# A two-layer block: the first layer's state kept as 64x64 blocks, and the last heads divided on chip

**Trace summary.** The page is one execution under the profiler, slowest core; times in us unless marked ns, Lnnn a source line. Parts: engine busy times, 40 slices in busy tenths (PEclk is TensorE's granted clock), DMA queues, the critical chain, the costliest instruction groups (busy, mean ns, idle before and its releaser), DMA issues.

```text
span 1028.7 us, 16635 instructions
## 1 busy us (share of the span) xinstructions
PE 929.5 (90%) x6216; PEld 651.3 (63%) x6216; DVE 832.1 (81%) x1276; ACT 557.7 (54%) x826; POOL 626.5 (61%) x575
## 2 busy tenths in 40 slices
PE   2688899999999789779999999999999999999993
PEld 1456678778787667755565566656656666566552
DVE  7778999998998752678888888888897888878882
ACT  3334555555555436254666565657656666666560
POOL 5464666666666300195966696678668766866690
PEclk9989999999999989989999999999999999999997
DMA  8000000000000030220110122011111111121010
GB/s 223 16 1 1 2 1 1 2 1 1 2 2 2 1 82 2 82 72 6 55 59 13 52 69 70 19 42 60 62 30 53 60 45 29 60 71 34 30 41 26
DMA packets 25006, 38.13 MB, mean 37 GB/s; under 512 B 9336, under 2 KB 15500, under 8 KB 22880
## 3 DMA queue, kind: packets, MB, share of 16 engines
q1 hardware_dynamic: 23296, 34.81, 11.2%
q10 hardware_dynamic: 1632, 2.27, 0.7%
HBM read 28.29 MB, written 1.44 MB: 29 GB/s over the span
## 4 chain that ended last, share of the span: by engine, by line
PE 54%; POOL 18%; DVE 13%; issue 8%; ACT 5%; DMA 1%; SPq 1%; POOLq 0%; ACTq 0%; DVEq 0%
POOL hdl L1090 10%; PE bank L1117 9%; PE bank L1119 7%; PE bank L1118 7%; PE quad L1158 5%; PE bank L1379 5%; POOL hdh L1088 4%; PE bank L1268 3%; PE quad L1243 3%; ACT ex L626 2%; PE quad L1152 2%; PE quad L1420 2%; PE quad L1315 1%; PE bank L1208 1%; PE bank L1350 1%
## 5 line engine op out<-in xcount | busy, mean ns | idle before, releaser
L933 DVE TENSOR_REDUCE mx<-quad 128x4 f32<-128x2048 f32 x64 | 146.3, 2286 | 40.1 <-PE quad L1410 40.0
L1088 POOL CAST hdh<-xn 128x512 fp32r<-128x512 f32 x96 | 66.3, 690 | 143.7 <-ACT xn L611 143.7
L626 ACT ACTIVATE ex<-quad 128x2048 f32<-128x2048 f32 x64 | 120.6, 1884 | 50.1 <-PE quad L1420 49.9
L1090 POOL TENSOR_TENSOR hdl<-hd,hdh 128x512 fp32r<-128x512 f32 x96 | 129.7, 1351 | 7.7
L1090 POOL TENSOR_TENSOR hdl<-xn,hdh 128x512 fp32r<-128x512 f32 x96 | 128.8, 1341 | 7.7
L611 ACT ACTIVATE hd<-bank,b1c 128x512 f32<-128x512 f32 x128 | 88.1, 688 | 64.0 <-POOL hdl L1090 33.5
L1117 PE MATMUL bank<-hdh,W2h 128*128 128x512 f32 x256 | 111.3, 435 | 2.7 <-DVE hdl L943 2.7
L611 ACT ACTIVATE xn<-bank,b1c 128x512 f32<-128x512 f32 x128 | 87.9, 687 | 34.3 <-POOL hdl L1090 19.5
L1119 PE MATMUL bank<-hdl,W2h 128*128 128x512 f32 x256 | 101.0, 395 | 0.0
L1118 PE MATMUL bank<-hdh,W2l 128*128 128x512 f32 x256 | 100.7, 393 | 0.0
L1117 PE MATMUL bank<-cH,W1h 128*128 128x512 f32 x192 | 81.2, 423 | 0.7 <-DVE cL L960 0.7
(11 more groups left out here) (295 smaller groups left out, 2275.4 us busy)
## 6 DMA issues: line engine op xcount, KB each, us to landing
cwB<-gate_rows SPq DMA_DIRECT2D x16, 1024.0 KB, 4.7
kx<-kqh SPq DMA_DIRECT2D x32, 64.0 KB, 2.1
qx<-kqh SPq DMA_DIRECT2D x32, 64.0 KB, 2.1
ex<-in_L_ffn_W SPq DMA_DIRECT2D x1, 1024.0 KB, 5.4
kx<-kql SPq DMA_DIRECT2D x16, 64.0 KB, 2.1
qx<-kql SPq DMA_DIRECT2D x16, 64.0 KB, 2.1
num<-ob SPq DMA_DIRECT2D x16, 64.0 KB
rec<-rec_rows SPq DMA_DIRECT2D x32, 32.0 KB, 2.1
```

The lines of the kernel that those rows point to most:

```text
L626: act.activation(ex[:, t % 2, :, :], quad[:, :, :], ACT.Exp, scale=float(AD) ** -0.5).then_inc(ROUND["exps_ready"], 1)
L933: dve.tensor_reduce(mx[:, t, :], quad[:, :, :], AX_X, ALU.max, negate=True).then_inc(ROUND["score_max"], 1)
L1088: pool.tensor_copy(hdh[:, m % RING, :], tile(n)).then_inc(ROUND["pool_split"], 1)
L1090: pool.tensor_tensor(hdl[:, m % RING, :], tile(n), hdh[:, m % RING, :], ALU.subtract).then_inc(ROUND["pool_split"], 1)
```

**Timings so far.**

- median of 3 runs: 1027.67 us
- profiled execution, its own time: 1030.62 us
- its span in the trace: 1028.7 us
- TensorE busy: 929.5 us (90%)
- VectorE busy: 832.1 us (81%)
- GpSimd busy: 626.5 us (61%)
- ScalarE busy: 557.7 us (54%)
- mean granted TensorE clock: 0.977

**Computes.**

```python
# first layer, 16 heads of 64, chunks of 64 tokens, state W (64x64) and bias bb per sequence and head
def step(carry, inp):
    W, bb = carry
    xq_c, xk_c, xv_c = inp
    lr = sigmoid(einsum('bhkc,hcd->bhkd', xk_c, theta) + tb)
    eta = token_eta * (lr / HD)
    Z1 = xk_c @ W + bb
    x_hat = (Z1 - mean(Z1)) / std(Z1)
    gxh = (g * x_hat + be - (xv_c - xk_c)) * g
    grad_x = (HD * gxh - gxh.sum(-1) - x_hat * (gxh * x_hat).sum(-1)) / (HD * std)
    Wn, bn = W - einsum('bhkc,bhkd->bhcd', eta * xk_c, grad_x), bb - (eta * grad_x).sum(-2)
    Zq = xq_c @ Wn + bn
    return (Wn, bn), xq_c + g * (Zq - mean(Zq)) / std(Zq) + be
# second layer, 16 heads of 8, T = 512, and R = 4 rounds of a mixture of E = 4 experts
num = einsum('bhts,bhsd->bhtd', e, v); den = e.sum(-1) + EPS      # e = exp(s - max)
att = (num / den).reshape(B, T, 128) @ Wo.T + bo
hmid = gelu(einsum('nh,ehf->enf', cur, W1) + b1); cur = cur + gated sum of (hmid @ W2 + b2)
```

**Change tried.** The state is stored without its zero blocks, 64x64 for each head, and both its products and its update are issued as 64x64x64 matmuls, twice as many of half the width. Keys' and queries' products share two PSUM banks, one for even and one for odd heads. Two scalings by 1/64 on VectorE are gone: the factor sits in weights and in one fused operation. The order of the steps' parts changes on every engine. In the last round the inverses of the heads known so far are spread while the round runs; the last four heads are turned on TensorE, divided by VectorE, turned back and copied to `aT` by ScalarE. Cut to its core:

```diff
-        Wbd = sb("Wbd", [P, B, NP, P])
+        Wst = sb("Wst", [P, B, NP, HD])
...
-        zb, zqb, db_, misc = quad[:, 2, :], quad[:, 3, :], bank[6], bank[7]
+        z_of = quad[:, 2:4, 0:256].rearrange("p h (a c) -> p a h c", a=4)
+        zq_of = quad[:, 2:4, 256:512].rearrange("p h (a c) -> p a h c", a=4)
+        by_pair = lambda t: t.rearrange("p (a h c) -> p a h c", a=4, h=2)
+        db_, misc = bank[6], bank[7]
...
-                    dve.tensor_tensor(g3(xh[:, u, :]), g3(zb), per(sm[:, u, 2, :]), ALU.mult).then_inc(CHUNK["xhat_ready"], 1)
+                    dve.tensor_tensor(by_pair(xh[:, u, :]), z_of, per_pair(sm[:, u, 2, :]), ALU.mult).then_inc(CHUNK["xhat_ready"], 1)
+
+            def rate_of(s):
+                if s in LIVE:
+                    u = s % 4
                     hf, g = u // 2, u % 2
+                    dve.wait_ge(CHUNK["z_rdev"], s + 1)
...
+            def sum_gx(s):
+                if s in LIVE:
+                    u = s % 4
                     dve.wait_ge(CHUNK["gx_ready"], s + 1)
                     dve.tensor_reduce(sm[:, u, 4, :], g3(gx[:, u, :]), AX_X, ALU.add).then_inc(CHUNK["gx_sum"], 1)
-                    dve.wait_ge(CHUNK["gx_sum"], 2 * s + 1)
-                    dve.tensor_scalar(sm[:, u, 0, :], sm[:, u, 4, :], 1.0 / HD, None, ALU.mult).then_inc(CHUNK["gx_sum"], 1)
-                    dve.wait_ge(CHUNK["gx_sum"], 2 * s + 2)
-                    dve.tensor_tensor(g3(gw[:, u, :]), g3(gx[:, u, :]), per(sm[:, u, 0, :]), ALU.subtract).then_inc(CHUNK["gx_centred"], 1)
+
+            def centre(s):
+                if s in LIVE:
+                    u = s % 4
+                    dve.wait_ge(CHUNK["gx_sum"], s + 1)
+                    dve.scalar_tensor_tensor(out=g3(gw[:, u, :]), in0=g3(gx[:, u, :]), scalar=float(HD), in1=per(sm[:, u, 4, :]), op0=ALU.mult, op1=ALU.subtract).then_inc(CHUNK["gx_centred"], 1)
 
             def sum_gx_xhat(s):
                 if s in LIVE:
                     u = s % 4
                     dve.wait_ge(CHUNK["gx_xhat"], s + 1)
-                    dve.tensor_reduce(sm[:, u, 6, :], g3(t1[:, u, :]), AX_X, ALU.add).then_inc(CHUNK["gx_xhat_sum"], 1)
-                    dve.wait_ge(CHUNK["gx_xhat_sum"], 2 * s + 1)
-                    dve.tensor_scalar(sm[:, u, 5, :], sm[:, u, 6, :], 1.0 / HD, None, ALU.mult).then_inc(CHUNK["gx_xhat_sum"], 1)
+                    dve.tensor_reduce(sm[:, u, 5, :], g3(t1[:, u, :]), AX_X, ALU.add).then_inc(CHUNK["gx_xhat_sum"], 1)
...
-                    for hh in range(2):
-                        r = slice(64 * hh, 64 * hh + 64)
-                        st_ = Wbd[r, 2 * g:2 * g + 2, 4 * hf:4 * hf + 4, r]
-                        last = dve.tensor_tensor(st_, st_, dwb[r, :, :].rearrange("p k (a c) -> p k a c", a=4)[:, :, :, r], ALU.subtract)
-                    last.then_inc(CHUNK["state_updated"], 1)
+                    st_ = Wst[:, 2 * g:2 * g + 2, 4 * hf:4 * hf + 4, :]
+                    dve.tensor_tensor(st_, st_, dwb[:, :, 0:256].rearrange("p k (a c) -> p k a c", a=4), ALU.subtract).then_inc(CHUNK["state_updated"], 1)
...
-                sum_squares(s), sum_squares_q(s), rdev(s)
+                centre(s - 1), sum_squares(s), sum_squares_q(s), rdev(s), xhat(s), rdev_q(s)
                 if s % 2:
                     bias_low((s - 3) // 2)
-                xhat(s), rdev_q(s), normed(s), gradient(s), sum_gx_xhat(s), update(s - 2)
+                normed(s), rate_of(s - 1), gradient(s), update(s - 2), sum_gx(s), sum_gx_xhat(s)
                 if s == 0:
...
-                part(s - 1), less(s - 1), rated(s - 1), scaled(s), gx_xhat(s)
+                scaled(s), gx_xhat(s), rated(s - 1), part(s), less(s)
...
+            def bias_rows(s):
+                if s < 4 * NC + 4:
+                    if s >= 4:
+                        pe.wait_ge(CHUNK["bias_split"], s // 2 - 1)
+                    if s:
+                        pe.wait_ge(CHUNK["xhat_ready"], min(s, 4 * NC))
+                    if s > 4:
+                        pe.wait_ge(CHUNK["normed_ready"], s - 4)
+                    r = slice(32 * (s % 4), 32 * (s % 4) + 4)
+                    rows = Bhl[r, :].rearrange("p (a h c) -> p h a c", a=4, h=2)
+                    for h in range(2):
+                        pe.matmul(quad[:, 2 + h, :].rearrange("p (q a c) -> p q a c", q=2, a=4), pair[r, :], rows[:, h].unsqueeze(1).broadcast_to([4, 2, 4, HD]),
+                                  start=True, stop=False, skip_group_check=True)
+
+            def product(s, T, q):
                 hf, g = s % 4 // 2, s % 2
                 for a in range(4):
-                    for k in range(2):
-                        last = pe.matmul(to[64 * k:64 * k + 64, a * P:(a + 1) * P], T[:, 4 * hf + a, 2 * g + k, :], Wbd[:, 2 * g + k, 4 * hf + a, :],
-                                         start=False, stop=True, skip_group_check=True)
+                    for h in range(2):
+                        for k in range(2):
+                            heads, toks, cols = slice(64 * h, 64 * h + 64), slice(64 * k, 64 * k + 64), slice(256 * q + 64 * a, 256 * q + 64 * a + 64)
+                            last = pe.matmul(quad[toks, 2 + h, cols], T[heads, 4 * hf + a, 2 * g + k, :], Wst[heads, 2 * g + k, 4 * hf + a, :],
+                                             start=False, stop=True, skip_group_check=True)
                 return last
...
-                        for k in range(2):
-                            r, c = slice(64 * k, 64 * k + 64), slice(a * P, (a + 1) * P)
-                            last = pe.matmul(dwb[:, k, c], XK[r, s % 4, c], gw[r, s % 4, c], start=True, stop=True, skip_group_check=True)
+                        for h in range(2):
+                            for k in range(2):
+                                toks, c = slice(64 * k, 64 * k + 64), slice(a * P + 64 * h, a * P + 64 * h + 64)
+                                last = pe.matmul(dwb[64 * h:64 * h + 64, k, 64 * a:64 * a + 64], XK[toks, s % 4, c], gw[toks, s % 4, c],
+                                                 start=True, stop=True, skip_group_check=True)
...
-                if s:
-                    target(s)
-                turn(s - 2), bias_rows(s), XK_(s), state(s)
-                if s == 0:
-                    target(s)
-                keys(s), att(s - 2), dW(s - 2), queries(s)
-                if s % 2 == 0:
-                    bias(s // 2 - 1)
+                XK_(s), bias_rows(s), state_q(s), state(s), target(s)
+                if s % 2:
+                    bias((s - 3) // 2)
+                queries(s), att(s - 2), keys(s), dW(s - 2), turn(s - 1)
...
+                if R == B * R1 - 1:
+                    sums(B - 1)
...
-            gather(B * R1 - 1)
-            sums(B - 1)
-            inverses(B - 1)
...
+                    link(dve.memset(an[:, :, 0:96], 0.0))
+                    invert(B - 1)
...
+            dve.wait_ge(ROUND["last_turned"], 1)
+            o4 = bank[7][:, :].rearrange("p (t h d c) -> p t h d c", t=NT, h=QH, c=4)
+            link(dve.tensor_scalar(dn4[:, 0, :, :], o4[:, :, :, 0, 1], 1e-8, None, ALU.add))
+            link(dve.reciprocal(dn4[:, 1, :, :], dn4[:, 0, :, :]))
+            dve.tensor_tensor(an[:, :, 96:P].rearrange("p t (h d) -> p t h d", d=AD), o4[:, :, :, :, 0],
+                              dn4[:, 1, :, :].unsqueeze(3).broadcast_to([P, NT, QH, AD]), ALU.mult).then_inc(ROUND["last_turned"], 1)
...
+            act.wait_ge(ROUND["last_turned"], 3)
+            act.wait_ge(ROUND["heads_divided"], 2 * B)
+            act.activation(aT[96:P, :], bank[7][96:P, :], ACT.Copy).then_inc(ROUND["last_turned"], 1)
...
+            pe.wait_ge(ROUND["heads_taken"], B * R1)
+            for t in range(NT):
+                last = pe.transpose(bank[7][:, t * P:(t + 1) * P], ob[:, t * P:(t + 1) * P], ident)
+            last.then_inc(ROUND["last_turned"], 1)
+            pe.wait_ge(ROUND["last_turned"], 2)
+            for t in range(NT):
+                last = pe.transpose(bank[7][:, t * P:(t + 1) * P], an[:, t, :], ident)
+            last.then_inc(ROUND["last_turned"], 1)
+            pe.wait_ge(ROUND["last_turned"], 4)
```

More of the change, by code:

```diff
@@ L228, in build @@
         rec = sb("rec", [P, S])
+        an = sb("an", [P, NT, P])
+        dn4 = sb("dn4", [P, 2, NT, QH])
         aT = sb("aT", [P, S])
@@ L251, in build @@
             "score_max", "maxima_split", "maxima_turned", "q_ready", "turned_ready", "exps_ready", "hidden_ready",
-            "gelu_ready", "outputs_ready", "expert_scaled", "cur_added", "values_summed", "heads_taken", "heads_gathered", "sums_moved", "inverses_spread", "heads_divided",
+            "gelu_ready", "outputs_ready", "expert_scaled", "cur_added", "values_summed", "heads_taken", "heads_gathered", "sums_moved", "inverses_spread", "heads_divided", "last_turned",
             "logits_ready", "logits_taken", "logits_shifted", "gate_tanh", "gates_ready", "gates_turned", "gates_taken", "gates_stored",
@@ L267, in build @@
```

(117 more changed lines are left out.)

**Predicted.** TensorE was taken to set the pace over most of the recurrence. The kernel before, less recurrence start and end, plus TensorE's products and update, less kernel's end: 1027.7 - 3 + 1 - 11.3 = 1014.4 us, range 1003 to 1025.

**After the run.** The kernel now needs 5.2% less time.

The changed kernel takes 974.78 us (median of 4 runs, 973.86 to 975.86) against 1028.1 us for the kernel before on the same chip: a ratio of 0.948, 95% interval 0.9464 to 0.9497, or 53 us less. The forecast was 1014 us, 1003 to 1025. The profiled span fell from 1028.7 to 971.7 us; the profiled execution before was, at 1030.6 us, a little slower than the four that were timed, so the spans differ by more than the medians.

What follows compares the result with a forecast made beforehand.

Steps and rivals of the forecast that it cites:

- the pitch of a quarter-array matmul: State products and update on TensorE: 29 to 34 ns a record, giving -0.2 to +0.3 us a step.
- The prediction's +1 us for TensorE: Recurrence, 32 steps: doubled record counts at half the width change TensorE's time by -6 to +9 us, taken as +1.
- The rival that was named: Recurrence: a group's four tiles don't overlap, about 56 ns a record, 77 us more, about 1090 us; slower overall had 0.11.
- What VectorE sheds: Recurrence: dropping the 1/64 scalings and one of two update operations buys little, except in the first and last steps.
- The start and end of the recurrence: First steps, led by VectorE's chain, and last steps, which are latency: 3 us less for both from VectorE's lighter work.
- The kernel's end: After the last heads' copy: 10.3 us less before the output matmuls, 1 us from TensorE not idling; moved work hidden.
- the prediction's 3.3 us: Between last heads' copy and output matmuls afterwards: eight transposes, three small VectorE operations and a copy, about 3.3 us with handovers.

**Why the prediction was wrong: the price of a quarter-array matmul, and a limit that wasn't there yet.**

The prediction said 1014 us, from three terms: the recurrence about unchanged on TensorE (+1 us), 3 us less at its start and end, 11.3 us less at the kernel's end. The kernel takes 974.8 us instead of 1028.1 us.

**The main cause** of the 53 us is that TensorE, which set the pace of the recurrence before, needs 1.28 us less in each step, and that VectorE's work was cut and the parts of the step reordered at the same time, so that TensorE could use it. Storing the state without its zero blocks made the two products 1.09 us instead of 1.90 us and the update 0.62 us instead of 1.09 us; the mean step of the middle units, 8 to 28 of the recurrence's 32, fell from 9.01 to 7.67 us. With the block state taken out of the changed kernel and all else kept, it takes 1006.8 us and a step 8.88 us. With the block state alone on the kernel before it takes 1025.0 us and a step 8.86 us, because the chain of waits then runs through VectorE and GpSimd, with gaps of 18 us on TensorE in 177.

**The step that failed** is the pitch of a quarter-array matmul. The pitch is the time from one record to the next, and a float32 matmul leaves two records. It was priced at 29 to 34 ns, from 128 records elsewhere in the kernel before that took 3.70 us. Those records have 32 weight columns, so a quarter of the array, but stream 128 columns, and the new matmuls stream 64. The pitch was carried over as if it were a floor; half of it, 14.5 ns, would have given 64 x 0.0145 = 0.93 us for the products, and 1.09 us was measured (17 ns). The starts of single records show why. In the kernel before, two records of the state products start 7 ns apart, and the next two 109 ns after the first; the records with 32 weight columns start in fours, 109 ns from four to four; full-array records with 128 columns follow each other after 111 to 112 ns. The new records stream 64 columns, start in fours within 20 ns, and the next four follow after 59 ns. So in these traces the streamed columns set the time from group to group, and the part of the array how many records make a group. The prediction's +1 us for TensorE over the 32 steps should have been 32 x -1.28 = -41 us. A check was at hand: half of each 128x128 state tile was zeros and half of each update was never used, so half of the work was removed, and the time fell by a factor of 1.74 and 1.76.

The rival that was named, that the tiles don't overlap and the kernel takes 1090 us, was the right question. With the same matmuls ordered so that four in a row use the same quarter, a record takes 41 to 46 ns in the mean and the kernel 1040.5 us (one run); most of its records start 50 to 61 ns after the one ahead. In the changed kernel neighbours use different quarters and a record takes 17 to 19 ns. By the Trainium skill, TensorEngine Tiling (Array Packing), Key Properties, different tiles can load weights and multiply in parallel; the trace agrees, with four records started within 20 ns.

**What VectorE sheds**, two scalings by 1/64 and one of two operations of the state's update, was said to buy little. That is true as long as TensorE has no gap: with the 128x128 state tiles kept, the lighter VectorE and the new order together took 2.5 us off the middle units' 180.1 us. It was wrong for the changed one. VectorE's work was 8.16 us a step, above the new step of 7.67 us. With VectorE's former operations put back into the changed kernel it takes 990.1 us, and VectorE is busy 156.5 of 160.3 us in the middle units. With the former order it takes 992.6 us at a step of 8.35 us, with no engine busy throughout. The reasoning stopped at the first limit and didn't ask for the second.

**The start and end of the recurrence** were priced at 3 us. The stretch to the first product fell by 2.6 us, units 0 to 8 by 9.8 us and the end by 7.7 us. With all of the change but the block state, units 0 to 8 still fall by 5.3 us. In the kernel before, the chain of waits there spends 46 us on VectorE and 12 on GpSimd of 79 us, and without the block state 28 and 11 of 74 us, so the mechanism, VectorE's chain, was right and the size too small. At the recurrence's end the gain without the block state is 6.4 us, but only 3.0 of them are the change's: TensorE's granted clock was at 0.5 for most of 11 us there in the kernel before, and with the same recurrence at full clock that stretch took 64.5 us and not 67.9. What set the clock back is open.

**The kernel's end** was right in mechanism, and close in size because its misses nearly cancel. Forecast were 10.3 us less between the last heads' copy and the output matmuls, 1 us less in those matmuls, and nothing paid in the last round. The first is 9.1 us, 13.6 us before and 4.5 us after: the division on chip stands behind two additions of the last expert on VectorE, which the prediction's 3.3 us left out (it also counted two VectorE operations before where there are three, with the division). The second is 1.7 us, from 3.8 to 2.1 us, as the granted clock was 0.50 before and 1.00 after. It is not assured: with VectorE's former load put back into the changed kernel these matmuls ran at 0.50 again, though TensorE had no long idle time ahead of them. The third is 0.8 us: the last round took 33.5 us with the old end and 34.3 us in each trace with the new one. Together that is 10 us; with the new end alone on the kernel before it takes 1020.0 us, ratio 0.9912 (0.9891 to 0.9932), 7 to 11 us less.

**What to carry to other kernels.**

Price a matmul on a part of the array by both its width and its share of the array, and see whether neighbours in program order fall on different parts: the same instructions took 1.09 us or 2.62 us by order alone. When a change relieves the limiting engine, compare its new step with the next engine's busy time per step and with the chain of handovers; here the block matmuls alone gave 4 us, and the lighter VectorE and the new order without them 2.5 us in the middle units, while taking any one of the three out of the changed kernel cost 32, 15 or 18 us. Look at zeros and unused outputs in a matmul as work, and at their share as the first estimate of the gain.

**What the runs showed of the hardware that was not expected.**

64 records of 64x64x64 float32 matmuls, each with its weight load, took 1.09 us when quarters alternate, 17 ns a record and 34 ns a matmul, at a granted clock of 1.00. The Trainium skill, TensorEngine Tiling (Array Packing), Instruction Overhead, gives about 60 cycles of overhead a matmul and equal latency for 1 and 60 columns; taken as a floor between records, that is an estimate of 25 ns at 2.4 GHz, and the measured 17 ns is below it. The measurement decides: it is no floor on the pitch of records on alternating tiles. On one tile nothing here is below it, with 50 ns and more between records.

Behind another on its own quarter such a record mostly started after 50 to 61 ns, about half of the 111 ns of a 128-column record with 128x128 weights (16 records in 1.78 us). It is close to the 59 ns after which the next four start when the quarters take turns.

The costs of small operations moved with their place. The eight-element product L766 of the kernel after took 0.15 us at one place of a step and 0.74 us in the next, and GpSimd's L1067 had a median of 1498 ns where the same operation had 1044 ns before (L1049). Both go with the new order: with the former order put back into the changed kernel the GpSimd operation has a median of 1043 ns again, and the eight-element product has a median of 0.16 us and not 0.31. Which neighbour costs the time is open.
